# A pre-norm block on eight cores: group 0's first scores ahead of group 1's products, and the low-rank product taken from PSUM

## The chip, the cores and the metric

The kernel runs on the eight NeuronCores of one Trainium2 chip. Each core takes one sequence of the batch (2048 tokens of 512 features) and all the weights; the cores exchange nothing. The metric is the device time of the slowest core, in microseconds (us). The engines are named as in the profile: PE is TensorE (matrix products), DVE is VectorE, ACT is ScalarE, POOL is GpSimd, SP is SyncE, which here only issues DMA transfers.

## The reference

One transformer block with two kinds of attention and a quantised feed-forward layer:

```
x = x + attention(layernorm(x));  x = x + ffn(layernorm(x))

attention:  q, k, v = split(x @ qkv_w + qkv_b), 16 heads of 32
            local  = softmax over the 128 positions before a query, in blocks of 128
            pooled = mean of x over chunks of 32 rows (64 latents)
            rq = x @ rq_w + rq_b;  rk, rv = split(pooled @ rkv_w + rkv_b), 4 heads of 32
            remote = softmax(rq rk, only chunks before the query's) rv @ rout_w + rout_b
            gate = sigmoid(local @ gl_w + remote @ gr_w)
            return (gate * local + (1 - gate) * remote) @ out_w + out_b
ffn:        s = max|kernel| / 7;  w = clip(round(kernel / s), -8, 7) * s
            return x @ w + bias + (x @ a) @ b          a: 512 x 16, b: 16 x 512
```

The kernel adds the low-rank product a·b to the rounded weights once, so that the feed-forward layer is one product.

## The kernel before, in words

**Number format.** Large products run in float16 with every operand split into a high and a low half, three products for each pair (`three`, L551: high·high, high·low, low·high). Weights and activations are scaled by powers of two, found on the chip from their largest absolute values. That takes three rounds: DVE reduces the weights to maxima, PE transposes them (`turn_tops`), DVE takes the maximum (`gather_tops`), PE spreads it over the partitions (`spread_tops`), DVE computes the scales. Round 1 is for the query/key weights, round 2 for value, latent and remote weights, round 3 for output and feed-forward weights.

**Groups and steps.** The 2048 rows are 8 groups of 256. A group is 8 steps of local attention, each one block of 128 rows by 4 heads: `scores` (PE, L565 against the block before, into bank `ps_prev`, and L573 against its own block, into `ps_own`), `take_prev` (ACT, L906/L908), `combine` (DVE, L1496 puts in the own block's half, L1500 takes row maxima), `exps` (ACT, L917), `invert` (DVE, L1505), `normalise` (POOL, L1257), `turn` (PE transposes, L582, into `ps_pt`), `part` (DVE, L1512 and L1513), and, every second step for two steps, `attend` (PE, L597, into `ps_loc`). On PE the turn of a step comes two steps after its scores, its attend three or four after.

**What is laid over the steps.** While group g runs its steps, PE also computes the projections of group g+1 (`qk` in four chunks of 24 matmuls, `rq`, `latent_kv`), the values and latent attention of group g, and the remote, gate, output and feed-forward products of groups g-1 and g-2. The list `between` in PE's `body` says which goes into which step, and the lists `early`, `late` and `work` say it for ACT, POOL and DVE. Below, (g, s) is step s of group g, and "chunk n" is chunk n of the next group's query/key product. A chunk goes from PE to ACT (L951, to float32), DVE (L1587, the high half), POOL (L1189, the low half) and then by DMA from `qk_s` into the stacked operands `q_st` and `k_st` (`stack`, L477, 12 transfers each, issued by SP). Chunks 0 and 1 are queries, 2 and 3 keys. The first scores of a group wait for all 24 transfers.

**Order and buffers.** The order on each engine is written out by hand and kept by semaphores; no scheduler moves anything. Four PSUM banks `wide` are handed out in turn by the table `RING`: a product may start when the bank's user four places before has been read. `ps_prev`, `ps_own`, `ps_pt`, `ps_loc` belong to local attention.

**Around the start of group 0.** The call with g = -1 computes the scales, splits weights and projects group 0. The weight chain for feed-forward is: round 3, clip (DVE, L1439), round (L1445), add a·b (L1451), then split. In the kernel before a·b is computed ahead of group 0 in four products of 16 ranks (L533) and copied by ACT into `ys` and `yT`.

## Time and profile before

| | us |
|---|---|
| device time, 3 runs | 444.37, 457.53 (median), 460.47 |
| profiled execution, its own time | 446.0 |
| its span on the slowest core (core 7) | 444.2 |
| spans of the other cores | 440.0 to 443.0 |
| PE, DVE busy | 395.3 (89%), 390.2 (88%) |
| ACT, POOL busy | 284.2 (64%), 286.0 (64%) |
| chain that ended last | PE 76%, DVE 9%, ACT 7%, issue 3%, DMA 3%, POOL 2% |

The span runs from the first to the last instruction of a core. All times of rows are counted from its start. A row of the timeline gives the start, the duration, the engine, the source line, the operation, the tiles (output<-input), the shapes and, in brackets, how long the engine had been idle and what released it; an engine with a q behind its name is its queue issuing transfers. A matmul row's duration runs to its modelled end, so that rows of PE can overlap. PEclk is the share of TensorE's full clock that was granted: 1.00 is 2.4 GHz and 0.50 is 1.2 GHz.

### The profile page before, as it was taken

The numbers are of one execution on the slowest core, as the hardware profiler recorded it, in microseconds if no ns is written. First come the engines' busy times: TensorE is split into PE (matmuls) and PEld (weight loads), VectorE is DVE, ScalarE is ACT, GpSimd is POOL, SyncE is SP. The second block draws the span as 40 slices with busy tenths as digits, with TensorE's granted clock in tenths as the row PEclk, the third lists the DMA queues.
The fourth block names the chain that finished last, engine by engine and source line by source line (L and its number), as shares of the span: only waits on it lengthen the run. The fifth ranks groups of instructions, "written<-read, shape, count | busy, mean of one in ns | idle before, by whom it ended". The sixth has DMA issues, their size and how long they took to land.

```text
span 444.2 us, 11845 instructions; the slowest of 8 cores (440.0 to 444.2 us)
## 1 busy us (share of the span) xinstructions
PE 395.3 (89%) x4292; PEld 281.1 (63%) x4292; DVE 390.2 (88%) x837; ACT 284.2 (64%) x994; POOL 286.0 (64%) x277
## 2 busy tenths in 40 slices
PE   0384889759998999999999999999999999889895
PEld 0273568446874786578657866787668765645643
DVE  4697968999899999899989998999899869999862
ACT  1363648986786588548854786479557955697421
POOL 3973205573787778567866787578847763868632
PEclk9998588977999999999999999999999999999999
DMA  6988400335033422372337233823252334001001
GB/s 178 290 82 269 120 2 12 80 77 121 1 75 94 128 48 67 106 156 50 73 95 168 49 74 84 180 49 72 72 144 49 73 84 131 0 4 47 3 24 71
DMA packets 45896, 38.94 MB, mean 88 GB/s; under 512 B 29888, under 2 KB 30912, under 8 KB 45840
## 3 DMA queue, kind: packets, MB, share of 16 engines
q1 hardware_dynamic: 43872, 38.03, 35.0%
q8 instruction: 34, 0.56, 0.5%
q0 software_dynamic: 416, 0.17, 0.2%
q10 hardware_dynamic: 1552, 0.01, 0.2%
q14 instruction: 22, 0.18, 0.1%
HBM read 15.64 MB, written 4.19 MB: 45 GB/s over the span
## 4 chain that ended last, share of the span: by engine, by line
PE 76%; DVE 9%; ACT 7%; issue 3%; DMA 3%; POOL 2%; SPq 1%; DVEq 0%; ACTq 0%
PE wide L551 50%; PE ps_pt L582 6%; PE ps_loc L597 6%; PE ps_own L573 3%; DMA stage<-L_attn_qkv_w 3%; PE ps_prev L565 2%; PE wide L677 1%; PE wide L753 1%; DVE prob_t L1513 1%; ACT lat_s L978 1%; DVE prob L1496 1%; ACT qk_f L951 1%; ACT prob L917 1%; PE wide L700 1%; DVE prob_t L1512 1%
## 5 line engine op out<-in xcount | busy, mean ns | idle before, releaser
L1257 POOL TENSOR_TENSOR prob<-prob,pinv 128x512 f32<-128x512 f32 x64 | 66.8, 1043 | 75.2 <-DVE pinv L1505 75.2
L917 ACT ACTIVATE prob<-prob,ebias 128x128 f32<-128x128 f32 x256 | 100.0, 391 | 2.1
L551 PE MATMUL wide<-xT,wqk 128*128 128x256 f16 x768 | 94.7, 283 | 4.1 <-DVE wqk L399 4.1
L551 PEld LDWEIGHTS wide<-xT,wqk 128*128 128x128 f16 x768 | 77.3, 102 | 15.6 <-DVE wqk L399 4.1
L908 ACT ACTIVATE prob<-ps_prev 128x512 f32<-128x512 f32 x60 | 35.5, 592 | 58.3 <-PE ps_prev L568 58.3
L1189 POOL TENSOR_TENSOR qk_s<-qk_f,qk_s 128x512 f16<-128x512 f32 x32 | 38.2, 1195 | 31.1 <-DVE qk_s L1587 31.1
L1512 DVE TENSOR_TENSOR prob_t<-ps_pt,prev_t 128x512 f32<-128x512 f32 x64 | 43.0, 672 | 15.2 <-PE ps_pt L582 14.9
L917 ACT ACTIVATION_READ_ACCUMULATOR prob<-prob,ebias 128x1 f32 x256 | 47.9, 187 | 0.0
L1496 DVE COPY_PREDICATED prob<-own_mask,ps_own 128x512 f32<-128x512 int32 x64 | 46.5, 727 | 1.6 <-ACT prob L906 1.5
L551 PE MATMUL wide<-wv,xT 128*128 128x512 f16 x192 | 46.6, 394 | 0.0
L1500 DVE TENSOR_REDUCE negm<-prob 128x4 f32<-128x512 f32 x64 | 43.9, 686 | 2.2
L551 PE MATMUL wide<-wffn,yT 128*128 128x512 f16 x192 | 44.1, 379 | 0.9 <-ACT yT L935 0.9
L582 PE MATMUL ps_pt<-ident,prob 128*128 128x128 f32 x256 | 41.3, 285 | 2.5 <-POOL prob L1257 1.3
L1513 DVE TENSOR_TENSOR prob_t<-ps_pt,own_t 128x512 f32<-128x512 f32 x64 | 43.5, 680 | 0.0
L551 PE MATMUL wide<-wout,mT 128*128 128x512 f16 x192 | 42.9, 379 | 0.1
L951 ACT ACTIVATE qk_f<-wide,qkv_bias 128x256 f32<-128x256 f32 x64 | 26.6, 466 | 21.8 <-PE wide L551 21.8
L597 PE MATMUL ps_loc<-prob_t,vals 128*32 128x128 f32 x1024 | 36.9, 282 | 1.9 <-DVE prob_t L1513 1.9
L582 PEld LDWEIGHTS ps_pt<-ident,prob 128*128 128x128 f32 x256 | 28.7, 143 | 12.5 <-issue 7.6
L597 PEld LDWEIGHTS ps_loc<-prob_t,vals 128*32 128x32 f32 x1024 | 26.5, 112 | 12.1 <-issue 8.3
L551 PEld LDWEIGHTS wide<-wffn,yT 128*128 128x128 f16 x192 | 18.5, 98 | 21.7 <-ACT yT L935 1.2
L551 PEld LDWEIGHTS wide<-wout,mT 128*128 128x128 f16 x192 | 18.3, 98 | 21.1 <-POOL mT L1215 0.6
L551 PEld LDWEIGHTS wide<-wv,xT 128*128 128x128 f16 x192 | 18.4, 100 | 20.7 <-issue 3.0
(248 smaller groups left out, 848.4 us busy)
## 6 DMA issues: line engine op xcount, KB each, us to landing
q_st<-qk_s SPq DMA_DIRECT2D x96, 64.0 KB, 2.0
k_st<-qk_s SPq DMA_DIRECT2D x96, 64.0 KB, 2.0
xin<-L_attn_x SPq DMA_DIRECT2D x9, 512.0 KB, 5.1
y<-stage SPq DMA_DIRECT2D x16, 256.0 KB, 2.1
stage<-L_attn_x SPq DMA_DIRECT2D x7, 512.0 KB, 5.4
stage<-L_attn_qkv_w SPq DMA_DIRECT2D x4, 512.0 KB, 10.3
vals<-L_attn_qkv_w SPq DMA_DIRECT2D x1, 1024.0 KB, 17.1
prob_t<-L_attn_rkv_w SPq DMA_DIRECT2D x1, 512.0 KB, 12.8
```

What stands on the lines that cost most here:

```text
L551: mm = pe.matmul(outp, lhs(a, k), rhs(b, k), start=(t == 0), stop=(t == len(terms) - 1))
L582: mm = pe.transpose(ps_pt[:, h * P:h * P + P], prob[:, slot(g, s), h, :], ident[:])
L597: mm = pe.matmul(ps_loc[HD * h:HD * h + HD, c * P:c * P + P], vals[:, p, j + side, f:f + HD], prob_t[:, s % 2, side, h, :], start=(side == ...
L908: act.activation(dst, ps_prev[:], ACT.Copy).then_inc(prev_out, 1)
L917: ins = act.activation(prob[:, slot(g, s), h, :], prob[:, slot(g, s), h, :], ACT.Exp, scale=r_exp, bias=ebias[:, s % 2, h:h + 1], accum_ou ...
L951: ins = act.activation(qk_f[:, n % 2, u, :], ring_bank(g, "qk", n)[:, u * GTOK:u * GTOK + GTOK], ACT.Identity, bias=qk_bias[:, f:f + 1], s ...
L1189: pool.tensor_tensor(qk_s[:, 1, 2 * n:2 * n + 2, :], qk_f[:, n % 2], qk_s[:, 0, 2 * n:2 * n + 2, :], ALU.subtract).then_inc(qk_lo, 1)
L1257: pool.tensor_tensor(prob[:, slot(g, s)], prob[:, slot(g, s)], pinv[:, s % 2].unsqueeze(2).to_broadcast([P, HQ, P]), ALU.mult).then_inc(no ...
L1496: dve.copy_predicated(prob[:, slot(g, s)], own_mask[:].unsqueeze(1).to_broadcast([P, HQ, P]).bitcast(I32), ps_own[:].rearrange("p (h k) -> ...
L1500: dve.tensor_reduce(negm[:, s % 2], prob[:, slot(g, s)], AX_X, ALU.max, negate=True).then_inc(max_done, 1)
L1512: dve.tensor_tensor(prob_t[:, s % 2, 0], src, prev_t[:].unsqueeze(1).to_broadcast([P, HQ, P]), ALU.mult)
L1513: dve.tensor_tensor(prob_t[:, s % 2, 1], src, own_t[:].unsqueeze(1).to_broadcast([P, HQ, P]), ALU.mult).then_inc(pt_out, 1)
```

## The change

1. **Start of group 0.** The latent scores, the turn of the latent values and the first values of group 0 come ahead of its steps as before, but turn_x, pooling, chunk 0 and the latent keys of group 1 no longer do: they are laid over steps 0 to 2, and every later chunk comes one step later than in the other groups. A table `FIRST` gives the ring order for group 0.
2. **Low-rank product.** a is scaled on ACT (`scale_a`), a·b goes into ring banks two and two (after `rq` in step 6 of group 0, and in step 0 of group 1), and DVE adds it from PSUM to the rounded weights (`quantise_add`), without ACT's copies. The clip moves to step 4, the round to step 5.
3. **Work moved between engines, before group 0.** ACT instead of DVE makes the high halves of group 0's chunks and normalises group 1's rows. Three of the twelve `k_st` transfers of group 0 are issued by ACT. The second round of maxima comes ahead of chunk 2 and gives its first scales directly from PSUM. The gate weights move ahead of group 0, the third round's maxima into step 0.
4. **Splits of weights.** The remote weights are split in steps 2 and 3, the output weights in steps 5 and 6 (ACT) and 6 and 7 (POOL), one half each; the feed-forward weights in steps 0 and 1 of group 1 (ACT) and 1 and 2 (POOL).
5. **Small things.** 52 matmuls whose result nobody reads (12, 24 and 16 of 128x128 into `ps_own`) stand before and behind PE's waits ahead of group 0. `latent_kv` on DVE scales in one instruction and places the heads by a product with a mask, instead of four instructions of 32 rows.

```diff
+FIRST = [("ls", 0, 0), ("vt", 0, 0), ("v", 0, 0), ("xt", 0, 1), ("xt", 1, 1), ("pool", 0, 1), ("qk", 0, 1), ("kv", 0, 1),
+         ("qk", 1, 1), ("qk", 2, 1), ("v", 1, 0), ("qk", 3, 1), ("lt", 0, 0), ("rq", 0, 1),
+         ("ab", 0, 0), ("ab", 1, 0), ("lo", 0, 0), ("ab", 2, 0), ("ab", 3, 0)]
...
-        ring_uses = [(kind, n, g + of) for g in range(-1, NG - 1) for kind, n, of in RING
+                    "lo": lo_out, "rq": rq_out, "out": x2_done, "ab": w_ffn_done}
+        ring_uses = [(kind, n, g + of) for g in range(-1, NG - 1)
+                     for kind, n, of in (FIRST if g == 0 else RING)
...
+        def bias_of_x(pool, g):
+            after(pool, rstd1, g + 1)
+            pool.tensor_tensor(nbias[:], nmean[:], rstd[:, 0], ALU.mult).then_inc(nbias1, 1)
+        def norm_of_x_by_act(act, g):
+            act.wait_ge(nbias1, 1)
+            for j in range(GT_TILES):
+                act.activation(xin[:, j, :], xin[:, j, :], ACT.Identity, scale=rstd[:, 0, j:j + 1],
+                               bias=nbias[:, j:j + 1]).then_inc(xn1, 1)
+            after(act, pool_mm, g)
+            for j in range(GT_TILES):
+                after(act, xn1, GT_TILES * g + j + 1)
+                act.activation(xs[:, j, 0, :], xin[:, j, :], ACT.Copy).then_inc(xhi, 1)
...
-                    stack(k_st, (0, 1, 0), slice(NC, 2 * NC), k_stacked, g)
+                    stack(k_st, (0, 1, 0), slice(NC, 2 * NC), k_stacked, g, HQ if g >= 0 else HQ - 1)
...
             def a_times_b(k):
-                pe.wait_ge(a_copied, 1)
+                pe.wait_ge(a_scaled, 1)
                 pe.wait_ge(b_in, 16 * KC)
+                ring_free(pe, 0, "ab", k)
                 r = slice(HD * k, HD * k + HD)
-                pe.matmul(ab_banks[k][:], a_t[r], b_low[r], start=True, stop=True).then_inc(ab_mm, 1)
+                ring_done(pe.matmul(ring_bank(0, "ab", k)[:], a_t[r], b_low[r], start=True, stop=True), "ab")
...
-                    qk(g, 0), qk(g, 1), qk(g, 2)
+                    qk(g, 0), qk(g, 1)
                     turn_tops(1), spread_tops(1)
+                    qk(g, 2)
+                    turn_a()
                     qk(g, 3)
-                    turn_a()
-                    a_times_b(0), a_times_b(1)
-                    pe.wait_ge(ab_copied, 1)
-                    a_times_b(2), a_times_b(3)
+                    keep_warm(ps_own[:, 0:P], 12)
                     latent_kv(g), rq(g)
+                    keep_warm(ps_own[:, 0:P], 24)
                     return
                 if g == 0:
+                    latent_scores(g), latent_v_turn(g), values(g, 0)
+                    keep_warm(ps_own[:, 0:P], 16)
                     pe.wait_ge(consts, CONSTS)
-                    pe.wait_ge(ab_copied, KC)
-                    between[0](), between[1]()
-                    turn_tops(2)
+                    between = [
+                        lambda: turn_x(g, 0),
+                        lambda: (turn_x(g, 1), pool_rows(g)),
+                        lambda: (turn_tops(2), qk(g, 0), latent_kv(g)),
+                        lambda: (spread_tops(2), qk(g, 1)),
+                        lambda: qk(g, 2),
+                        lambda: (values(g, 1), qk(g, 3)),
+                        lambda: (latent_turn(g), rq(g), a_times_b(0), a_times_b(1)),
+                        lambda: latent_out(g),
+                    ]
                 for s in range(STEPS):
                     scores(g, p, s)
-                    if (g, s) == (0, 0):
-                        spread_tops(2)
-                    if g or s > 1:
-                        between[s]()
+                    if (g, s) == (1, 0):
+                        a_times_b(2), a_times_b(3)
+                    between[s]()
...
+            def stack_last_k():
+                act.wait_ge(qk_lo, NC)
+                for row, part in enumerate((0, 1, 0)):
+                    act.dma_start(k_st[HD * row:HD * row + HD, 0, HQ - 1, :, :],
+                                  qk_s[HD * (HQ - 1):, part, NC:2 * NC, :]).then_inc(k_stacked, 16)
...
+            def qk_high(g, n):
+                after(act, qk_out, 4 * (g + 1) + n + 1)
+                act.activation(qk_s[:, 0, 2 * n:2 * n + 2, :], qk_f[:, n % 2], ACT.Copy).then_inc(qk_hi, 1)
...
+                if g == 0:
+                    early[0:2] = [lambda: x_turned(g, 0), lambda: x_turned(g, 1)]
+                    late[1:6] = [lambda: None] + [lambda n=n: qk(g, n) for n in range(4)]
...
-                    qk(g, 0), qk(g, 1), qk(g, 2), qk(g, 3)
+                    qk(g, 0), qk_high(g, 0), qk(g, 1), qk_high(g, 1)
                     act.wait_ge(up_done, 2)
-                    high_half(act, "rkv"), high_half(act, "rq"), high_half(act, "v")
+                    high_half(act, "rkv"), high_half(act, "rq")
+                    qk(g, 2), qk_high(g, 2)
                     copy_a()
-                    copy_ab(0), copy_ab(1), copy_ab(2), copy_ab(3)
+                    qk(g, 3), qk_high(g, 3)
+                    high_half(act, "v")
+                    stack_last_k()
+                    act.wait_ge(scales_done, 2)
+                    load_scale(r_rq, s_rq), load_scale(r_rem, s_rem), load_scale(r_gate, s_gate)
+                    rq(g)
                     for n in range(2):
                         act.wait_ge(out_in, 32)
                         act.activation(wout[:, 0, n * HALF:n * HALF + HALF], w_out[n], ACT.Abs,
                                        accum_out=out_sum[:, n:n + 1]).then_inc(out_sums, 1)
-                    act.wait_ge(scales_done, 2)
-                    load_scale(r_rq, s_rq), load_scale(r_rem, s_rem), load_scale(r_gate, s_gate)
-                    rq(g)
-                    high_half(act, "rout")
-                    act.wait_ge(high_done["rout"], 1)
-                    scale_in_place(act, "rout", 0)
+                    norm_of_x_by_act(act, g + 2)
                     return
-                if g == 0:
-                    x_turned(g, 0), x_turned(g, 1)
                 for s in range(STEPS):
                     take_prev(g, p, s)
-                    if g or s > 0:
...
-            prepared = {(0, 5): [lambda: out_high(0), lambda: out_high(1), scale_ab],
-                        (1, 0): [lambda: ffn_high(0), lambda: ffn_high(1)]}
+            prepared = {(0, 2): [rout_high], (0, 4): [scale_a], (0, 5): [lambda: out_high(0)],
+                        (0, 6): [lambda: out_high(1)], (1, 0): [lambda: ffn_high(0)], (1, 1): [lambda: ffn_high(1)]}
...
+                if g == 0:
+                    early = [lambda: None, lambda: None, lambda: None, lambda: split_qk(g, 0), lambda: split_qk(g, 1),
+                             lambda: split_qk(g, 2), lambda: (split_x(g, 0), split_qk(g, 3)), lambda: split_x(g, 1)]
...
+                    second_maxima()
                     pooled_parts(g)
-                    second_maxima(0, 3)
-                    qk_high(g, 0)
-                    second_maxima(3, 7)
-                    qk_high(g, 1)
+                    gather_tops(1)
+                    second_ups()
+                    second_scales()
+                    low_half(dve, "rkv"), low_half(dve, "rq")
                     stats_x(g)
-                    qk_high(g, 2)
-                    gather_tops(1)
-                    take_tops(1)
-                    second_scales()
-                    qk_high(g, 3)
-                    norm_x(g)
-                    low_half(dve, "rkv"), low_half(dve, "rq"), low_half(dve, "v")
+                    dve.wait_ge(v_row_in, 16)
+                    dve.tensor_scalar(v_bias[:], v_bias[:], col(up, M), None, ALU.mult)
+                    low_half(dve, "v")
                     latent_kv(g)
-                    third_maxima()
+                    gate_weights()
                     dve.wait_ge(consts, CONSTS)
                     return
                 if g == 0:
-                    work[0](), work[1]()
-                    gather_tops(2)
+                    latent_v_turned(g), latent_mask(g), values(g, 0)
+                    work = [lambda: (third_maxima(), third_tops()),
+                            lambda: pooled_parts(g),
+                            lambda: gather_tops(2),
+                            lambda: (take_tops(2), qk_high(g, 0), latent_kv(g), stats_x(g)),
+                            lambda: (quantise_clip(), qk_high(g, 1), latent_invert(g)),
+                            lambda: (quantise_round(), qk_high(g, 2), norm_x(g)),
+                            lambda: qk_high(g, 3),
+                            lambda: (quantise_add(0), quantise_add(1), latent_parts(g))]
...
-            prepared = {(0, 0): [lambda: take_tops(2)], (0, 3): [third_scales], (0, 5): [quantise_clip],
-                        (0, 7): [gate_weights, quantise_round, quantise_add]}
+            prepared = {(0, 3): [third_scales], (0, 5): [lambda: values(0, 1)],
+                        (1, 0): [lambda: quantise_add(2), lambda: quantise_add(3)]}
...```

The order on PE where group 0 begins, before: `wide<-ident,xs` is turn_x, `wide<-pool,xs` the pooling, `wide<-wv,xT` the values, `wide<-xT,wqk` a chunk, `wide<-pooled,wrkv` the latent keys; the rows with k_st are the first scores.

```order
L606 MATMUL wide<-ident,xs 128x128 x16
L624 MATMUL wide<-pool,xs 128x4 x16
L551 MATMUL wide<-wv,xT 128x512 x12
L677 MATMUL wide<-rk_bd,rqT 128x256 x2
L738 MATMUL wide<-ident,rvT 128x128
L551 MATMUL wide<-xT,wqk 128x256 x24
L551 MATMUL wide<-pooled,wrkv 128x8 x24
L538 MATMUL ps_pt<-ident,amax 128x128
L565 MATMUL ps_prev<-k_st,q_st 128x128 x4
```

And now, from the latent scores to chunk 0 in step 2:

```order
L711 MATMUL wide<-rk_bd,rqT 128x256 x2
L771 MATMUL wide<-ident,rvT 128x128
L583 MATMUL wide<-wv,xT 128x512 x12
L550 MATMUL ps_own<-ident 128x128 x16
L597 MATMUL ps_prev<-k_st,q_st 128x128 x4
...
L640 MATMUL wide<-ident,xs 128x128 x8
...
L658 MATMUL wide<-pool,xs 128x4 x16
...
L570 MATMUL ps_loc<-ident,amax 128x128
L583 MATMUL wide<-xT,wqk 128x256 x24
L583 MATMUL wide<-pooled,wrkv 128x8 x24
L614 MATMUL ps_pt<-ident,prob 128x128 x4
```

The first scores move ahead of turn_x, pooling, chunk 0 and the latent keys, and the third round's transposition (L570) now stands in step 2, ahead of chunk 0.

The order on DVE in steps 5 to 7 of group 0, from the round to the additions of a·b: `qk_s<-qk_f` is the high half of a chunk (here 2 and 3), `vals` the second values, COPY_PREDICATED the combine of a step.

```order
L1512 TENSOR_SCALAR x2n<-x2n 128x1024
L1656 CAST qk_s<-qk_f 128x512
L406 TENSOR_SCALAR xin<-xin,meanvar,rstd 128x512 x2
...
L1664 SCALAR_TENSOR_TENSOR vals<-wide,scales,v_bias 128x512
L1565 COPY_PREDICATED prob<-own_mask,ps_own 128x512
L1569 TENSOR_REDUCE negm<-prob 128x4
L1656 CAST qk_s<-qk_f 128x512
...
L1565 COPY_PREDICATED prob<-own_mask,ps_own 128x512
L1569 TENSOR_REDUCE negm<-prob 128x4
L1519 SCALAR_TENSOR_TENSOR x<-x,wide 128x512 x2
```

Before, the last chunk's cast stood behind the combine of step 5, ahead of the second values, the rows' normalisation, the clip and the round; now it stands behind the combine of step 6 and behind all four of them.

## Rows read from the trace of the kernel before

**Rows 1.** The page: busy time of the engines, and TensorE's clock in 40 slices.

```profile
PE 395.3 (89%) x4292; PEld 281.1 (63%) x4292; DVE 390.2 (88%) x837; ACT 284.2 (64%) x994; POOL 286.0 (64%) x277
PEclk9998588977999999999999999999999999999999
```

**Rows 2.** Windows of core 7: stretch, length, busy us (instructions) of engines, clock, DMA.

```profile
90.00:100.00 10.00, 6.51 (x80) 4.86 (x81) 9.86 (x17) 7.96 (x31) 7.63 (x6) 0.75 0.31 73
150.00:200.00 50.00, 50.00 (x581) 37.30 (x580) 47.19 (x100) 33.45 (x131) 37.53 (x35) 1.00 0.40 94
```

**Rows 3.** Timeline of PE around group 0, start and duration first.

```profile
61.71 0.39 PE L565 MATMUL ps_prev<-k_st,q_st 96*128 96x128 f16 x4
65.60 5.33 PE L551 MATMUL wide<-xT,wqk 128*128 128x256 f16 x24
75.32 2.79 PE L551 MATMUL wide<-xT,wqk 128*128 128x256 f16 x24
96.39 0.39 PE L565 MATMUL ps_prev<-k_st,q_st 96*128 96x128 f16 x4
98.89 0.59 PE L624 MATMUL wide<-pool,xs 128*128 128x4 f16 x16 [1.87 <-POOL xs L389]
99.34 5.28 PE L551 MATMUL wide<-wv,xT 128*128 128x512 f16 x12
106.32 0.39 PE L565 MATMUL ps_prev<-k_st,q_st 96*128 96x128 f16 x4
111.52 0.39 PE L565 MATMUL ps_prev<-k_st,q_st 96*128 96x128 f16 x4
```

**Rows 4.** Windows of PE alone: busy, clock, DMA share, GB/s.

```profile
66.00:68.00 2.00, 2.00 (x12) 0.50 0.04 8
72.00:80.00 8.00, 7.93 (x102) 1.00 0.17 42
```

**Rows 5.** Timeline of SP's queue: the stacking transfers. Last, landing of `k_st` transfers.

```profile
33.70 8.30 SPq L477 DMA_DIRECT2D q_st<-qk_s  x12
43.24 7.30 SPq L477 DMA_DIRECT2D k_st<-qk_s  x12
86.16 7.31 SPq L477 DMA_DIRECT2D k_st<-qk_s  x12
...
DMA to landing us min/median/max: 1.9/2.0/2.4
```

**Rows 6.** Timeline before group 0: the value weights' split, one matmul group each.

```profile
42.83 2.00 ACT L394 ACTIVATE wv<-vals,up 128x2048 f16<-128x2048 f32 x1
45.05 1.22 PE L533 MATMUL ps_prev<-loc 32*128 32x512 f32 x1 [4.52 <-ACT loc L892]
46.13 1.06 PE L533 MATMUL ps_own<-loc 32*128 32x512 f32 x1
47.75 2.34 DVE L399 SCALAR_TENSOR_TENSOR wv<-vals,up,wv 128x2048 f16<-128x2048 f32 x1
415.08 1.28 PE L521 MATMUL ps_prev<-ident 128*128 128x128 f16 x20
```

**Rows 7.** Windows of DVE alone: busy (instructions), clock, DMA share, GB/s.

```profile
52.31:56.80 4.49, 4.41 (x9) 0.82 0.28 106
61.91:62.53 0.62, 0.58 (x2) 1.00 0.00 0
62.87:94.43 31.56, 28.77 (x68) 0.85 0.21 51
```

**Rows 8.** DVE from 62 to 104 us by form: count, busy us, mean ns, idle before.

```profile
L1439 DVE TENSOR_SCALAR x<-x,int 128x1024 f32<-128x1024 f32 x1 | 2.7, 2651 | 0.0
L1439 DVE TENSOR_SCALAR x2n<-x2n,int 128x1024 f32<-128x1024 f32 x1 | 1.6, 1643 | 0.0
L1565 DVE TENSOR_SCALAR rk_bd<-wide,scales,rkv_bias 32x8 f32<-32x8 f32 x4 | 1.1, 281 | 0.0
L1445 DVE TENSOR_SCALAR x<-x 128x1024 f32<-128x1024 f32 x1 | 0.7, 675 | 0.0
```

160 lines of the change are left out of this document (89 added, 71 removed).

## The prediction

> **What bounds the kernel now.** I read the page first: PE is busy for 89% of the span and DVE for 88%, and the granted clock is full nearly everywhere; its low slices lie in the first quarter [rows 1]. The windows then split the span. From 150 to 200 us PE is busy for 50.0 of 50 us at clock 1.00, with DVE at 47.2: there PE's work alone sets the time, and the change leaves that work as it is. From 90 to 100 us PE has 6.5 of 10 us at clock 0.75 while DVE has 9.9: the end of group 0 belongs to DVE [rows 2]. So the change can act only until PE is saturated. I put that point at the scores of step (1,2), at 111.52 us; what comes later there comes later at the end, us for us. The timeline of PE gives the marks: scores (0,0) at 61.71, (1,0) at 96.39, (1,1) at 106.32, (1,2) at 111.52 [rows 3].
>
> The same rows show TensorE's two levels. A chunk of 24 matmuls takes 2.79 us at full clock and 5.33 at 65.60, where the granted clock is 0.50, that is 1.2 GHz; ahead of it PE had done little but the short scores of three steps. The values at 99.34 take 5.28, behind a stretch in which PE was a third idle [rows 2 to 4].
>
> The sum is made against the profiled execution, 446.0 us with a span of 444.2. It lies 11.5 below the median of the three timed runs (457.53) and 1.6 above their lowest. 2% is about 9 us, what a measurement of this kernel can tell from no change.
>
> **Ahead of group 0: 11 us gained.** Two things release scores (0,0). The first is SP's queue. It is free for stacking at 33.7 whatever the engines do, since the loads ahead of it have not changed. Twelve `q_st` issues take 8.3 us, to 42.0. Nine of the twelve `k_st` issues are left on SP: 9/12 of 7.3 = 5.5, to 47.5, and the last lands at about 49 [rows 5]. The three on ACT are issued meanwhile, ahead of its `rq`. The second is the values' chain. The second round's maxima now stand ahead of chunk 2, so that I let chunk 3 end on PE at 38.0 (full clock) to 39.7 (partly at half), against 40.4. Then come ACT's eviction and cast, 1.4, its high half of the value weights, 2.0, DVE's low half, 2.34 [rows 6], the latent keys, 0.7, and on PE latent scores, turn and values, 4.0: 48.5 to 50.1. Sixteen unread matmuls at 1.28/20 = 0.064 each add 1.0 [rows 6]. I take scores (0,0) at 50.6 and the first combine 1.1 later, at 51.7, where before it stands at 62.87 [rows 7]. The copies of a·b, on PE's path before, are gone. The unread matmuls cost nothing elsewhere, since PE waits there.
>
> **DVE through group 0.** DVE's window from the combine of (0,0) to a point in step 6 is 31.6 us long, with 28.8 busy [rows 7]. The new order does the same there, and in addition:
> - the third round's maxima and the pooled halves, 4.4 [rows 7]
> - the third gather, 0.6 [rows 7]
> - the round, 2 x 0.675 = 1.35 [rows 8].
>
> It saves on the latent keys: four instructions, 1.1, become one and a product with a mask, one value instruction instead of two; -0.6, between 0 and -1.1 [rows 8]. The clip cost 2.7 + 1.6 = 4.3, but the round, of the same size, 1.35 [rows 8]. These are the bounds of the clip at its new place; I take 2.0, near the lower, since POOL has nothing to do in front of step 4's clip. The Trainium skill (SBUF — State Buffer, "Who interferes with whom") says that a VectorE operation in a two-port mode and a GpSimd operation shut each other out for a whole instruction; that would explain the spread, and by it a clip that met POOL again would cost 4.3 and the sum be 2.3 us more. Total: 28.8 + 4.4 + 0.6 + 1.35 - 0.6 - 2.3 = 32.2, and 0.5 of gaps.
>
> One wait is new. DVE's maxima end at 51.7 + 1.45 + 4.0 = 57.1. The combine of (0,1) stands behind them, and scores (0,2) behind that combine, at 57.8; PE has had nothing to do since about 55. Then come scores, transposition, chunk 0, latent keys and only then the turn of step 0: 0.9 + 0.3 + 5.33 (half clock, as at 65.60) + 0.75 + 0.6, to 65.7. DVE needs that turn at 61.2: 4.5 us of waiting. At full clock it would be 1.9. I take 4.6 for all waits.
>
> So the combine of (0,6) and the cast of chunk 3 end at 51.7 + 32.2 + 0.5 + 4.6 = 89.0.
>
> **The keys of group 1: the gain is lost here.** Chunk 3 now comes a step later, behind round, normalisation and second values. After its cast POOL needs 1.2, SP issues 12 transfers in 7.3 with the last landing 2.0 after its start, 8.7 in all [rows 5]: 89.0 + 1.2 + 8.7 = 98.9, and scores (1,0) at 99.0. Before, the same transfers began at 86.16 and scores (1,0) came at 96.39. DVE would be ready for (1,0) at about the same time by its own work: part, combine (0,7), two additions, latent halves and another part after 89.0 make 6.4, plus a wait for PE, whose first a·b waits for the ring bank of the second values.
>
> **From scores (1,0) to (1,2).** PE has been idle for some 4 us, so it starts at half clock: scores 1.0, a·b twice 2.1 (45.05 to 47.19 [rows 6]), pooling 0.6, values 3.7 (between 2.75 and 5.28 [rows 3]), attends 1.1, turn 0.6: 9.1, to 108.1. Before, this took 9.9. Then the latent scores wait for a ring bank that holds a·b, and DVE frees it only after its part behind that turn: 1.3 + 0.7 = 2.0, against 0.7 of scores that hide it. PE waits 1.3. The rest of the step is the 4.7 of before (5.2 from 106.32 to 111.52, less the scores), to 108.1 + 2.0 + 4.7 = 114.8.
>
> **Sum.** 114.8 - 111.5 = +3.3: 446.0 + 3.3 = 449.3, so **449 us**. The other moves cost nothing: ACT's splits in steps 2 to 6 lie in its free time (8.0 busy of 10 [rows 2]); POOL's too (7.6 of 10); moved high halves ahead of group 0 lie beside PE's chunks, and without that cover would cost 0.5 us each on the values' chain.
>
> **Rivals.**
> - **The early start carries through** (faster). If the keys land before DVE is done with step 7 and PE stays at full clock, group 0 takes as long as before, and the first combine's 11.2 us stay: 435. For it: scores (0,0) really have 11 us of air. Against: 4.4 + 0.6 + 1.35 of DVE work come into the group, and chunk 3 a step later. 8%.
> - **Nothing lost, nothing won.** Full clock in chunk 0 (-2.6), values' chain at its lower end (-1.1), clip at 1.35 (-0.65), values (1,0) at full clock (-0.95): 449.3 - 5.3 = 444. 25%.
> - **The ring of banks and a cold PE** (slower). The first a·b in step 6 waits for `values` (0,1), the last thing in DVE's step 5. Behind it in PE's queue stand two attends, turn (0,4) and scores (0,7). From the point at which the second values end later than 88 us, PE's idle time at half clock, and not the transfers, sets (1,0). With the clip at 4.3 (+2.3), latent keys unchanged (+0.6), chunk 3 of group 0 at half clock (+1.3), values (1,0) wholly so (+1.6) and one more chunk at half clock on the way (+2.5) it is 449.3 + 8.3 = 458; any more and it passes 2%. 17%.
> - **The change does not do what it says:** k transfers on ACT do not land earlier, or scores (0,0) wait for something else until 55. Then all shifts by 4, to 453, inside the range.
>
> **Numbers.** My forecast of 446 to 455 has 50%, the rivals 8, 25 and 17. The predicted time is 449. Downward the range goes to 444, and 2.5 lower since PE's later waits in group 1 may shrink and single executions differ (444.37 against 446.0): 441. Upward it takes in 458 and some of the spread of the timed runs, whose median lies 11.5 above the profiled one: 461. Faster by over 2% (under 437): 8%; within 2%: 75%; slower (over 455): 17%.
>
> **What would show it.** Right: scores (0,0) near 51; PE idle ahead of scores (0,2), then a chunk of over 5 us at clock 0.50; SP's second `k_st` block beginning near 90; scores (1,0) near 99 released by that transfer; L711, the latent scores of group 1, waiting for DVE's L1519. Wrong: `k_st` beginning before 86, or scores (1,0) released by DVE or ACT; chunk 0 in 2.8 us; scores (1,2) before 110. If (1,2) came as I say and the end did not, PE would not be the bound behind it.

## The result

The changed kernel takes 453.0 us (median of four runs, 451.8 to 455.3; the profiled run 452.7, its span 451.0). Against the kernel before on the same chip its ratio is 1.0215, with an interval of 1.0142 to 1.0288. Timed again in five rounds it is 453.7 against 445.6 us: **1.0187, interval 1.0155 to 1.0219**. So it is some 8 us slower. Some executions of these kernels run several per cent longer, among them the 457.5 and 460.5 us of the kernel before, and the ratios compare the others. The forecast was 449, a ratio within 2% and 3.3 us slower; the range of 441 to 461 held the time, but the loss is more than twice the sum's.

The page of the changed kernel shows little of it (it answers to [rows 1]): DVE 85% for 88%, PE 88% for 89%, and the low slices of the clock in the first quarter again.

```profile
PE 398.3 (88%) x4344; PEld 283.5 (63%) x4344; DVE 382.5 (85%) x819; ACT 284.5 (63%) x997; POOL 288.0 (64%) x278
...
PEclk9999888968999999999999999999999999899999
...
PE 68%; DVE 13%; issue 7%; DMA 4%; POOL 3%; SPq 3%; ACT 2%; DVEq 0%; ACTq 0%; POOLq 0%
```

The timeline tells more. These are rows of TensorE on the slowest core, core 6, from group 0 to the point at which PE's work alone sets the pace (start, duration, what, and in brackets the idle time ahead with its releaser); they answer to [rows 3]:

```profile
51.12 0.38 PE L597 MATMUL ps_prev<-k_st,q_st 96*128 96x128 f16 x4 [1.30 <-DMA k_st<-qk_s]
...
57.70 0.61 PE L605 MATMUL ps_own<-k_st,q_st 96*128 96x128 f16 x4 [3.18 <-DVE prob L1565]
...
58.32 4.14 PE L583 MATMUL wide<-xT,wqk 128*128 128x256 f16 x24
62.29 0.75 PE L583 MATMUL wide<-pooled,wrkv 128*128 128x8 f16 x24
62.90 0.64 PE L614 MATMUL ps_pt<-ident,prob 128*128 128x128 f32 x4
...
98.70 0.58 PE L597 MATMUL ps_prev<-k_st,q_st 96*128 96x128 f16 x4 [5.74 <-issue]
...
99.67 2.08 PE L563 MATMUL wide<-ys,loc 32*128 32x512 f32 x4
...
102.13 4.38 PE L583 MATMUL wide<-wv,xT 128*128 128x512 f16 x12
...
107.94 0.39 PE L597 MATMUL ps_prev<-k_st,q_st 96*128 96x128 f16 x4
...
110.17 1.10 PE L711 MATMUL wide<-rk_bd,rqT 128*128 128x256 f32 x4 [1.59 <-DVE x2n L1519]
...
114.92 0.39 PE L597 MATMUL ps_prev<-k_st,q_st 96*128 96x128 f16 x4
```

Scores (0,0) start at 51.1, released on this core by the `k_st` transfer; on six of this trace's eight cores they stand without a gap behind the sixteen unread matmuls, the end of the values' chain. At 57.70 the other half of scores (0,2) has waited 3.18 us for the combine that stands behind the maxima, and chunk 0 behind it takes 4.14, part of it at half clock. At 98.70 scores (1,0) come after 5.74 us without work. The page names no releaser there; the queue of SP and the chain to it on DVE and GpSimd do. Cast of chunk 3, its split, the transfer, in order of time on the same core:

```profile
88.08 0.42 DVE L1656 CAST qk_s<-qk_f 128x512 f16<-128x512 f32 x1
88.58 1.16 POOL L1241 TENSOR_TENSOR qk_s<-qk_f,qk_s 128x512 f16<-128x512 f32 x1 [1.37 <-DVE qk_s L1656]
89.76 7.47 SPq L506 DMA_DIRECT2D k_st<-qk_s  x12
```

The last of twelve is issued at 97.2 and scores (1,0) follow at 98.7, 8.9 us behind the transfer's start. Before, that transfer began at 86.16 [rows 5] and scores (1,0) came 10.2 us later (median 10.5): there TensorE went from the turn ahead of them straight into them, so its own work set them, and in the median the transfer had 1.6 us to spare (kernel before, core 7):

```profile
95.92 0.63 PE L582 MATMUL ps_pt<-ident,prob 128*128 128x128 f32 x4 [0.73 <-DVE prob_t L1513]
96.39 0.39 PE L565 MATMUL ps_prev<-k_st,q_st 96*128 96x128 f16 x4
```

The windows of the changed kernel (stretch, length, busy us and instructions of PE, PEld, DVE, ACT, POOL, then the granted clock) show how cold PE comes out of the wait: 0.57 through scores, low-rank pair and values, with PE busy all along.

```profile
92.00:98.00 6.00, 0.96 (x8) 0.42 (x4) 4.73 (x10) 2.68 (x11) 4.24 (x4) 0.77 0.41 102
98.70:106.50 7.80, 7.79 (x45) 3.25 (x49) 1.80 (x4) 4.53 (x12) 0.12 (x1) 0.57 1.04 149
```

**Where the 8 us are.** The table has the starts of the scores as medians over the eight cores, before and changed, from two traces each (us):

| mark | before | changed | the forecast's marks: read on core 7 before, forecast for changed |
|---|---|---|---|
| scores (0,0) | 59.4, 58.6 | 50.3, 50.4 | 61.7, 50.6 |
| scores (1,0) | 93.8, 93.0 | 98.3, 98.4 | 96.4, 99.0 |
| scores (1,2) | 107.5, 107.3 | 114.7, 114.9 | 111.5, 114.8 |
| last matmul | 437.4, 436.7 | 445.9, 445.5 | |

By stretch, changed less before, and in brackets the forecast: to scores (0,0) -8.7 (-11.1); from there to (1,0) +13.6 (+13.7); to (1,2) +2.4 (+0.7); to the end +1.3 (0). Together +8.6 (+3.3).

### The profile page after: what moved, and what is told of

It is laid out like the page before. It is cut to its first block, busy times and chain, and to the rows that moved or that the text cites. A ratio compares the mean times of both kernels' runs of the same rounds, so it can differ in the third digit from the quotient of the medians.

```text
span 451.0 us, 11936 instructions; the slowest of 8 cores (445.8 to 451.0 us)
## 1 busy us (share of the span) xinstructions
PE 398.3 (88%) x4344; PEld 283.5 (63%) x4344; DVE 382.5 (85%) x819; ACT 284.5 (63%) x997; POOL 288.0 (64%) x278
## 4 chain that ended last, share of the span: by engine, by line
PE 68%; DVE 13%; issue 7%; DMA 4%; POOL 3%; SPq 3%; ACT 2%; DVEq 0%; ACTq 0%; POOLq 0%
PE wide L583 42%; PE ps_pt L614 7%; PE ps_loc L631 6%; SPq L506 3%; PE ps_prev L597 3%; PE ps_own L605 3%; DMA stage<-L_attn_qkv_w 2%; PE wide L711 2%; DVE prob L1565 2%; DVE prob_t L1582 1%; PE wide L786 1%; DVE qk_s L1656 1%; DMA y<-stage 1%; DMA k_st<-qk_s 1%; DVE prob_t L1581 1%
## 5 line engine op out<-in xcount | busy, mean ns | idle before, releaser
L583 PE MATMUL wide<-xT,wqk 128*128 128x256 f16 x768 | 93.1, 280 | 4.1 <-DVE wqk L427 4.1
L583 PEld LDWEIGHTS wide<-xT,wqk 128*128 128x128 f16 x768 | 76.6, 101 | 15.3 <-DVE wqk L427 4.2
L960 ACT ACTIVATE prob<-ps_prev 128x512 f32<-128x512 f32 x60 | 35.5, 592 | 67.6 <-PE ps_prev L600 67.6
L1241 POOL TENSOR_TENSOR qk_s<-qk_f,qk_s 128x512 f16<-128x512 f32 x32 | 39.5, 1234 | 34.2 <-DVE qk_s L1656 28.8
L1565 DVE COPY_PREDICATED prob<-own_mask,ps_own 128x512 f32<-128x512 int32 x64 | 46.2, 722 | 7.8 <-ACT prob L960 4.5
L583 PE MATMUL wide<-wv,xT 128*128 128x512 f16 x192 | 48.2, 404 | 0.0
L1569 DVE TENSOR_REDUCE negm<-prob 128x4 f32<-128x512 f32 x64 | 43.9, 686 | 2.2
L583 PE MATMUL wide<-wffn,yT 128*128 128x512 f16 x192 | 44.1, 379 | 0.9 <-ACT yT L987 0.9
L614 PE MATMUL ps_pt<-ident,prob 128*128 128x128 f32 x256 | 41.3, 284 | 3.0 <-POOL prob L1309 2.6
L583 PE MATMUL wide<-wout,mT 128*128 128x512 f16 x192 | 42.9, 379 | 0.1
L614 PEld LDWEIGHTS ps_pt<-ident,prob 128*128 128x128 f32 x256 | 28.3, 142 | 13.1 <-issue 7.1
L583 PEld LDWEIGHTS wide<-wv,xT 128*128 128x128 f16 x192 | 19.1, 103 | 22.5 <-issue 5.9
L597 PE MATMUL ps_prev<-k_st,q_st 96*128 96x128 f16 x256 | 25.5, 223 | 8.3 <-issue 6.9
L583 PEld LDWEIGHTS wide<-wffn,yT 128*128 128x128 f16 x192 | 18.5, 98 | 21.7 <-ACT yT L987 1.2
```

Source lines behind the costliest of these rows:

```text
L583: mm = pe.matmul(outp, lhs(a, k), rhs(b, k), start=(t == 0), stop=(t == len(terms) - 1))
L597: pe.matmul(ps_prev[:, h * P:h * P + P], q_st[:, p, h, c, j * P:j * P + P], k_st[:, kp, h, c, kj * P:kj * P + P], start=(h == 0), stop=Fal ...
L614: mm = pe.transpose(ps_pt[:, h * P:h * P + P], prob[:, slot(g, s), h, :], ident[:])
L960: act.activation(dst, ps_prev[:], ACT.Copy).then_inc(prev_out, 1)
L1241: pool.tensor_tensor(qk_s[:, 1, 2 * n:2 * n + 2, :], qk_f[:, n % 2], qk_s[:, 0, 2 * n:2 * n + 2, :], ALU.subtract).then_inc(qk_lo, 1)
L1565: dve.copy_predicated(prob[:, slot(g, s)], own_mask[:].unsqueeze(1).to_broadcast([P, HQ, P]).bitcast(I32), ps_own[:].rearrange("p (h k) -> ...
```

## Experiments

Each is a timed kernel; "changed" is the changed kernel. Marks are medians over the cores. Stretches are given since the first chunk starts up to 2 us apart on the cores of one trace, and since scores (0,0) stand at 48.8 to 49.4 in experiments 1, 3, 4, 5 and 9 and at 50.3 in the changed kernel, although the code up to there is the same: some 1 us of such a kernel's time need not be its edit's. By time alone experiments 2 to 6 and 9 are not told from the changed kernel, as their intervals overlap its 1.0155 to 1.0219; what is said of them rests on the marks.

**The kernel before, a second trace.** No edit.

> The kernel before, unchanged, for a second trace. My sum took scores (1,2) of before at 111.5 us, the slowest core of its trace, while the eight cores' median there is 107.5. If that core was late for reasons of its own (its loads landed 1.3 us later than the median's, and TensorE stood at half clock through its values (1,0)), the second trace has its median of scores (1,2) again at 107 to 108 and the slowest core, another one perhaps, late at another place. Rival (the last core is always late at scores (1,0) to (1,2)): the slowest core again has scores (1,2) 3 to 4 us behind the median.

It took 445.9 us. The median of scores (1,2) is 107.3 again. The rival is right as well: the slowest core, now core 3, has them at 110.4, 3.1 behind. But core 7, which gave the forecast its 111.5, is at the median this time:

```profile
59.98 0.39 PE L565 MATMUL ps_prev<-k_st,q_st 96*128 96x128 f16 x4
...
94.39 0.63 PE L565 MATMUL ps_prev<-k_st,q_st 96*128 96x128 f16 x4
...
97.02 4.04 PE L551 MATMUL wide<-wv,xT 128*128 128x512 f16 x12
...
107.70 0.39 PE L565 MATMUL ps_prev<-k_st,q_st 96*128 96x128 f16 x4
```

It is 1.7 earlier at (0,0) than in [rows 3], and its values (1,0) take 4.04 where they took 5.28 (5.28 on five cores of the first trace and on four of this one). A mark of one core in one run carries some 4 us that belong to the run.

**The changed kernel, again.**

> The changed kernel once more, timed beside the kernel before in five rounds, since its first ratio of 1.0215 was taken against six or seven runs of before at 443 to 445 us and the single-edit experiments on it (1.012 to 1.017) suggest that it stands nearer to 1.017. Expected 1.016 to 1.021; by its marks, the end 8.5 to 9.2 us behind that of before in the median core and 7 in the slowest. Its first mark to scores (1,0), which chip and run set apart by up to 1.3 us through the landing of the first loads, is 48.1 us in the first trace; if the loss is of the kernel and not of the run it is 47.5 to 48.5 again.

Measured: 1.0187; scores (0,0) to (1,0) 48.0 again; last matmul 8.8 us behind before's in the median. The loss is the kernel's.

**Experiment 1: the chunks back one step.** In all four engines; on DVE the clip, the round and the third scales go one step earlier with them. TensorE's list in short:

```diff
-    lambda: turn_x(g, 0),
-    lambda: (turn_x(g, 1), pool_rows(g)),
-    lambda: (turn_tops(2), qk(g, 0), latent_kv(g)),
+    lambda: (turn_x(g, 0), turn_x(g, 1), pool_rows(g)),
+    lambda: (qk(g, 0), turn_tops(2), latent_kv(g)),
     lambda: (spread_tops(2), qk(g, 1)),
     lambda: qk(g, 2),
-    lambda: (values(g, 1), qk(g, 3)),
+    lambda: qk(g, 3),
+    lambda: values(g, 1),
```

> The changed kernel with one part undone: group 1's rows and query/key chunks stand in group 0's steps 0, 1, 2, 3, 4 again instead of 0-1, 2, 3, 4, 5 (TensorE, ScalarE, VectorE and GpSimd alike; clip and round of the feed-forward weights, and the third scales, go one step earlier with them). Theory 1 (the chunks laid one step later make the cast of chunk 3 late, and with it the transfer that scores (1,0) wait for): the cast of chunk 3, 88.1 us in the changed kernel's slowest core, comes at about 81; the k_st transfer starts near 83 instead of 90; scores (1,0), 98.3 in the median core, start at 92 to 93, where TensorE's own work of step 7 ends, and the idle 5.7 us ahead of them falls under 1. The kernel takes 447 to 448 us, a ratio to the kernel before of 1.000 to 1.01. Rival (VectorE is full from 52 to 96 us whatever the order, so that the work of the steps only changes places): scores (1,0) move by less than 2 us, the kernel takes 451 to 453 us. Rival (third maxima): chunk 0 now lies under the maxima, TensorE doesn't idle before scores (0,2), but VectorE is as late as before.

Measured: 440.9 us, ratio 0.9907 (0.9878 to 0.9937), **0.9% faster than the kernel before**. Scores (0,0) to (1,0) take 38.5 us for 48.0. Theory 1 had the direction; the gains that it stated (cast at 81, scores (1,0) at 92 to 93, 447 us) were all too small. TensorE and the transfer on core 7:

```profile
51.78 2.79 PE L583 MATMUL wide<-xT,wqk 128*128 128x256 f16 x24 [0.71 <-ACT xT L979]
...
78.30 7.30 SPq L506 DMA_DIRECT2D k_st<-qk_s  x12
...
87.12 0.51 PE L597 MATMUL ps_prev<-k_st,q_st 96*128 96x128 f16 x4 [1.04 <-issue]
...
98.64 1.10 PE L711 MATMUL wide<-rk_bd,rqT 128*128 128x256 f32 x4 [1.59 <-DVE x2n L1518]
```

Chunk 0 now lies under the maxima and runs at full clock, 2.79 for 4.14 (on the changed kernel's eight cores 4.1 to 4.9), so that DVE has its turn when it wants it; chunk 3 is cast at 76.1 us, and in the median the transfer is 10.5 us earlier. Scores (0,2) still wait for the maxima, but TensorE has a chunk to do meanwhile. As chunks, clip and round moved together, the experiment doesn't say what each is worth.

**Experiment 2: four maxima ahead of group 0.**

```diff
+    third_maxima()
     latent_v_turned(g), latent_mask(g), values(g, 0)
-    work = [lambda: (third_maxima(), third_tops()),
+    work = [lambda: third_tops(),
```

> The changed kernel with one move: the four maxima over the feed-forward and low-rank tables (1.21 + 1.21 + 0.28 + 0.68 us of VectorE) go from step 0 of group 0 to before group 0's latent work, where VectorE waits 1.55 + 0.85 + 2.55 us for others; only the two 0.15 us maxima over sums stay in step 0. Theory 2 (the maxima in step 0 hold VectorE, TensorE's scores (0,2) wait for it, and all of VectorE's work to the cast of chunk 3 is 3.4 us later for them): scores (0,2) start about 3 us earlier, cast of chunk 3 at 85 instead of 88.1, scores (1,0) at 95 to 96 instead of 98.3, the kernel 2.5 to 3.5 us faster than the changed one, some 450 us, ratio to before 1.013. Rival (VectorE has 3.3 us of idle time after step 0 in which it waits for chunk 0, turn (0,0) and a prob tile, and takes the lateness up there): scores (1,0) move by less than 1 us and the time is the changed kernel's.

Measured: 1.0121 (1.0058 to 1.0184); scores (0,0) to (1,0) 44.4 for 48.0, -3.6, of which 3.3 reach (1,2). Of the 3.4 us of work none is seen ahead of the first combine, which still waits 0.39 us (core 3):

```profile
44.79 1.22 DVE L1388 TENSOR_REDUCE ffn_max<-x 128x1 f32<-128x1024 f32 x1 [1.92 <-DMA x2n<-L_ffn_kernel]
...
51.11 0.73 DVE L1565 COPY_PREDICATED prob<-own_mask,ps_own 128x512 f32<-128x512 int32 x1 [0.39 <-ACT prob L958]
...
53.85 2.79 PE L583 MATMUL wide<-xT,wqk 128*128 128x256 f16 x24
```

**Experiment 3: the cast of chunk 3 one place earlier.**

```diff
-    lambda: (quantise_round(), qk_high(g, 2), norm_x(g)),
-    lambda: qk_high(g, 3),
+    lambda: (quantise_round(), qk_high(g, 2), norm_x(g), qk_high(g, 3)),
+    lambda: None,
```

> The changed kernel with one move: VectorE casts chunk 3 of group 1 at the end of step 5's work (behind the normalisation) instead of behind combine (0,6), and GpSimd splits it in step 5 as well, ahead of splitting x. ScalarE wrote that chunk at 83.1 us and the cast came at 88.1. Theory 1 (scores (1,0) wait for the k_st transfer and that for the cast alone): the cast comes at about 84.8 to 85, the transfer starts at 86.5 to 87 instead of 90, scores (1,0) at 95 to 95.5 in the median core instead of 98.3, and the kernel is about 3 us faster than the changed one (450 us). Rival (the turn and the attend ahead of it set scores (1,0) once the transfer is earlier): step 7's work on TensorE ends at 93 or, with normalise (0,4) 1.2 us later on GpSimd, 94, so 3 us is nearly all that there is. Rival (group 1 waits for the low-rank product anyway): scores (1,0) earlier, scores (1,2) unmoved.

Measured: 1.0126 (1.0054 to 1.0198); scores (0,0) to (1,0) 44.4, -3.6, and TensorE's wait shrinks by as much (core 6):

```profile
82.47 0.42 DVE L1656 CAST qk_s<-qk_f 128x512 f16<-128x512 f32 x1
...
84.15 7.48 SPq L506 DMA_DIRECT2D k_st<-qk_s  x12
...
93.09 0.38 PE L597 MATMUL ps_prev<-k_st,q_st 96*128 96x128 f16 x4 [2.14 <-issue]
```

That settles theory 1: nothing but the cast and its split was moved; the transfer starts 3.6 us earlier behind scores (0,0) in the median, and scores (1,0) are 3.6 earlier with it.

**Experiment 4: the last additions ahead.**

```diff
     combine(g, p, s)
+    if (g, s) == (1, 0):
+        quantise_add(2), quantise_add(3)
...
-    (1, 0): [lambda: ffn_high(0)], (1, 1): [lambda: ffn_high(1)]
+    (1, 0): [lambda: ffn_high(0), lambda: ffn_high(1)]
```

> The changed kernel with the last two additions of the low-rank product (VectorE, 1.27 us) moved ahead in step (1,0), from behind its last work to right behind combine (1,0), where VectorE waits 3.8 us for the values; and ScalarE's high half of the second feed-forward block moved from the end of step (1,1) to the end of (1,0), where ScalarE idles 4.4 us. Theory 4/5 (the ring bank held by these products keeps latent scores (1,1) waiting 1.59 us, and the high half at 114.8 keeps take_prev (1,2) 1.5 us): the wait ahead of the latent scores falls to under 0.2 us, take_prev (1,2) comes right behind its scores, scores (1,0) stay at 98.3, scores (1,2) start at 113.2 instead of 114.7, the kernel is 1.5 to 2.5 us faster than the changed one. Rival (both lie beside waits of others): scores (1,2) move by less than 0.5 us, the time stays.

Measured: 1.0130 (1.0063 to 1.0198). Scores (1,1) to (1,2) take 5.2 us for 7.0, as in the kernel before, and (1,2) to (2,0) 32.6 for 33.6, again as before. Rows of TensorE, DVE and ACT on core 4:

```profile
100.27 1.28 DVE L1519 SCALAR_TENSOR_TENSOR x2n<-x2n,wide 128x512 f32<-128x512 f32 x2 [0.37 <-PE wide L563]
...
102.32 1.13 ACT L422 ACTIVATE wffn<-x2n,up 128x1024 f16<-128x1024 f32 x1
...
107.32 1.08 PE L711 MATMUL wide<-rk_bd,rqT 128*128 128x256 f32 x4
...
112.48 0.60 ACT L960 ACTIVATE prob<-ps_prev 128x512 f32<-128x512 f32 x1 [0.47 <-PE ps_prev L600]
```

In the changed kernel the same high half stood at 114.77, and with the rescaling behind it held the prob tile of (1,2) to 117.00, 2.1 us behind its scores (core 6):

```profile
114.77 1.15 ACT L422 ACTIVATE wffn<-x2n,up 128x1024 f16<-128x1024 f32 x1
115.95 1.15 ACT L433 ACTIVATE x2n<-x2n,up 128x1024 f32<-128x1024 f32 x1
117.00 0.58 ACT L960 ACTIVATE prob<-ps_prev 128x512 f32<-128x512 f32 x1
```

**Experiments 5, 9 and 10: TensorE kept at full clock.** 56 unread matmuls in the wait ahead of scores (1,0), then 100, then 100 with experiment 4's edit:

```diff
+    if (g, s) == (1, 0):
+        after(pe, prev_out, STEPS * g)
+        keep_warm(ps_prev[:, 0:P], 56)
     scores(g, p, s)
```

> The changed kernel with 56 more unread matmuls ahead of scores (1,0), into a bank whose last reader they wait for, where TensorE waits 5.7 us for the k_st transfer. Theory 3 (part of the loss is that TensorE comes out of this wait at its half clock: scores 0.58 for 0.39, the low-rank pair 2.08, values (1,0) 4.38 for 2.75 us): scores (1,0) start as before them, relative to scores (0,0), the values take 2.8 to 3.5 us, and scores (1,1) come 1.5 to 2.5 us earlier. If that carries, scores (1,2) and the end are as much earlier and the kernel is 1.5 to 2 us faster than the changed one. Rival (VectorE's chain through the last additions of the low-rank product is the bound in step (1,0) to (1,1)): that chain follows turn (0,7) and so TensorE, and moves with it, unless it is ScalarE or VectorE that are the later ones; then the wait ahead of the latent scores of (1,1) grows from 1.6 us by what the values lost, and scores (1,2) move by less than 0.5.

> The fifth experiment with 100 unread matmuls ahead of scores (1,0) instead of 56. The 56 took 3.29 us and ended 3.7 to 5 us before the k_st transfer released the scores; the values behind still took 4.1 us. A hundred end at about 99, on some cores a little behind the transfer. Theory 3 (the half clock behind the wait costs 1.5 to 2 us of the path): the a·b pair takes about 1.1, the values 2.75 us, scores (1,1) come 2.5 us earlier relative to scores (0,0) than in the changed kernel, less what the unread matmuls overrun (0 to 1 us); scores (1,2) as much. Rival (VectorE's additions and the latent scores' wait set (1,2)): scores (1,1) earlier, L711's wait longer, scores (1,2) unmoved within 0.5 us.

> The same with the fourth experiment's edit (last two additions and ScalarE's second high half moved ahead in step (1,0)). If both costs are real and separate, from scores (1,0) to (1,2) it takes 14.9 (the fourth experiment) less about 2 us, 12.5 to 13.5, near the 12.0 of the version with three edits, and the time is 2 us under the fourth experiment's ratio of 1.013: 1.008 to 1.010. If the half clock's price was hidden, it is the fourth experiment's 14.9 and 1.013 again.

With 56 the ratio is 1.0172 (1.0145 to 1.0199), not told from 1.0187: they end 3.2 to 5.0 us ahead of scores (1,0), and behind that idle time the pair takes 2.08 and the values 4.1 to 4.6 us. A hundred end 0.8 to 2.4 us ahead of them. The first rows are of core 5, the last two of core 2, where the unread matmuls ended 2.1 us ahead:

```profile
91.72 5.75 PE L550 MATMUL ps_prev<-ident 128*128 128x128 f16 x100
...
98.51 0.38 PE L597 MATMUL ps_prev<-k_st,q_st 96*128 96x128 f16 x4 [1.04 <-issue]
...
99.07 1.13 PE L563 MATMUL wide<-ys,loc 32*128 32x512 f32 x4
...
100.54 2.75 PE L583 MATMUL wide<-wv,xT 128*128 128x512 f16 x12
...
106.96 1.10 PE L711 MATMUL wide<-rk_bd,rqT 128*128 128x256 f32 x4 [1.59 <-DVE x2n L1522]
...
97.94 2.08 PE L563 MATMUL wide<-ys,loc 32*128 32x512 f32 x4
100.39 4.67 PE L583 MATMUL wide<-wv,xT 128*128 128x512 f16 x12
```

On six cores scores (1,0) to (1,1) take 6.2 us for 9.5; on cores 1 and 2 they take 9.3, with pair and values as before, although on cores 3 and 4 matmuls that ended 2.2 and 2.4 us ahead did help. The wait ahead of L711 stays at 1.59, as DVE's additions hang on the turn behind those values; the ratio is 1.0141 (1.0115 to 1.0167). With the additions moved too, (1,0) to (1,1) to (1,2) are 6.2 and 5.2 us (7.9 and 5.2 on core 2) and the ratio 1.0103 (1.0063 to 1.0143). So up to scores (1,2) the half clock (3.3 us) and the ring of banks (1.8) are two separate prices. They do not both reach the end: with both edits steps (1,6) and (1,7) take 13.9 us where they take 12.4 with one.

One us was lost on the way: in all three, scores (1,0) came 0.9 to 1.3 us later behind the start of the transfer than without the matmuls. It went into SP's queue. One of the twelve issues takes 1.2 to 2.0 us on every core where the others take 0.62 (in the changed kernel only two cores of the first trace have such an issue, of 1.3), so that the block is longer and the scores follow its end as before. The cause of that is open. Core 5 of the changed kernel, then of the one with 100:

```profile
86.06 7.30 SPq L506 DMA_DIRECT2D k_st<-qk_s  x12
...
88.73 8.26 SPq L506 DMA_DIRECT2D k_st<-qk_s  x12
```

**Experiment 6: without the 52 unread matmuls ahead of group 0.** The three calls with 12, 24 and 16 are left out.

> The changed kernel without the 12 + 24 + 16 unread matmuls ahead of group 0. My sum put them at no cost and no use, beside waits of TensorE. By that, scores (0,0) and all later marks move by less than 0.5 us and the ratio to the changed kernel is 1.00. Rival (they keep the clock up for what follows them, the latent work and scores (0,0)): without them scores (0,0) or chunk 0 at step 2 are later by up to 1.5 us, of which VectorE's maxima hide most, so the end is at most 1 us later.

Measured: 1.0138 (1.0107 to 1.0168), which just overlaps the changed kernel's 1.0187. No stretch of it is more than 0.5 us longer; chunk 0 takes 4.9 us in the median for 4.7. They bring nothing here. The sixteen take 1.06 us, and in the changed kernel's first trace six cores have scores (0,0) directly behind them, so there they do cost about that; the prediction's sum had them there at 1.0, which the expectation above forgets. Scores (0,0) stand 1.2 earlier than in the changed kernel, but as early in kernels that have the 52, so the time doesn't settle it.

**Experiments 7 and 8: versions.** The edits of 1, 2 and 4 together; and on top, for the ring bank and the transfer:

```diff
-    lambda: (quantise_round(), qk_high(g, 2), latent_invert(g)),
-    lambda: (qk_high(g, 3), norm_x(g)),
+    lambda: (quantise_round(), qk_high(g, 2), latent_invert(g), qk_high(g, 3)),
+    lambda: (values(g, 1), norm_x(g)),
```

with GpSimd's split of chunk 3 behind normalise (0,3).

> Three edits on the changed kernel together: group 1's work back one step (the first experiment), the four maxima ahead of group 0's latent work (the second) and the last two additions with ScalarE's high half moved ahead in group 1 (the fourth). Their marks against the changed kernel, each relative to its own scores (0,0), were -9.6, -3.7 and -0.5 us at scores (1,0), and -10.3, -3.4 and -1.7 at scores (1,2). If the maxima still lie on VectorE's path once the chunks are back (VectorE then has one wait, 0.2 us, between steps 1 and 6), scores (1,0) stand at 84.5 to 85.5 where the first experiment has 87.7, scores (1,2) at 98.5 to 100, and the kernel takes 436 to 437.5 us, 0.98 of the kernel before. Rival (the k_st transfer is by then no longer what scores (1,0) wait for, but TensorE's own work through turn (0,6), with its 1.8, 1.3 and 1.7 us of waits in steps 4 to 6): scores (1,0) gain 1 us or less, and the kernel takes 438 to 439.5.

> The version with three edits, and two more: VectorE casts chunk 3 at the end of step 4 (ScalarE has it at 70.4 us, the cast stood at 76.2) and GpSimd splits it behind normalise (0,3); and the second values of group 0 are evicted at once in step 5, ahead of the normalisation, so that the ring bank of the low-rank product comes free 3 us earlier (TensorE waits 1.65 us for it). If scores (1,0) wait for the k_st transfer alone (78.4 us start, 85.9 last issue, about 2 to land, scores at 88.5), the transfer starts behind that of q_st at 76 to 77 and scores (1,0) are 1.3 to 2 us earlier: 86.5 to 87; TensorE's own work, without the 1.65 us wait and not at half clock behind it, ends at 85 to 86. Then the kernel takes 438 us, 0.983 to 0.986 of before. Rival (TensorE's work behind the wait for the turn of (0,3), which now comes later on GpSimd, is the bound): scores (1,0) unmoved within 0.5 us, the time that of the version with three edits, 0.988.

The first: 439.6 us, **0.9878** (0.9852 to 0.9905). Scores (0,0) to (1,0) take 38.9 us, no less than in experiment 1. The transfer does start 0.8 us sooner behind scores (0,0), but on seven of eight cores TensorE comes to scores (1,0) without idle time: its own work sets them now, as the rival said, and edit 2 brings nothing. From there to (1,2) it is 12.1 for 15.7, as the ring's wait is gone and on those seven cores the values run at full clock (2.75). The second: 439.0 us, **0.9852** (0.9827 to 0.9877), the first stretch 36.5 us. On seven cores TensorE waits 1.1 to 1.2 us for the transfer again, their values take 4.0 to 5.2, and (1,0) to (1,2) is back up to 13.0. Its values on DVE, the pair of the ring without a wait, its transfer and scores (1,0) on core 3:

```profile
76.66 0.74 DVE L1664 SCALAR_TENSOR_TENSOR vals<-wide,scales,v_bias 128x512 f32<-128x512 f32 x1
...
79.39 1.13 PE L563 MATMUL wide<-ys,loc 32*128 32x512 f32 x4
...
76.47 7.30 SPq L506 DMA_DIRECT2D k_st<-qk_s  x12
...
85.28 0.38 PE L597 MATMUL ps_prev<-k_st,q_st 96*128 96x128 f16 x4 [1.07 <-issue]
```

Its last matmul is 6.8 us ahead of before's; the two versions' intervals overlap.

## Why the prediction was wrong, step by step

- **What bounds the kernel:** right in kind. Group 0's end is DVE's, and behind (1,2) PE carries a shift to the end, but for 1.3 us in the median.
- **Ahead of group 0, "11 us gained":** the new mark was right (50.6; measured 50.3 and 51.1 on the core shown), the gain was not: 8.7. The old mark, 61.71, is core 7's, 2.7 behind the median of two traces. What sets the new one was as forecast on six cores, the values' chain with the unread matmuls behind it; on the core shown it was the transfer, forecast to land at 49 and landed at 51.
- **DVE through group 0:** forecast 32.2 of work and 5.1 of waits and gaps to the cast of chunk 3 at 89.0; from the first combine at 52.27 (51.7) it was 32.1 of work and 4.2 of idle time, and the cast ended at 88.5. The clip took 1.5 and not 2.0. The maxima ended at 57.0 (57.1), chunk 0 took 4.14 on core 6 (5.33), and DVE waited 2.86 for the turn where I had 4.5. So the end is met partly by luck: a later start and shorter waits cancel.
- **The keys of group 1:** transfer at 89.8 (90), scores (1,0) at 98.7 (99.0). Experiment 3 shows that the place of the cast alone is worth 3.6 us, and experiment 1 that undoing the later step, with clip and round, is worth 9.5 of the 13.6 us. The other 4.1 are not taken apart; experiment 8 has 2.0 of them back.
- **From (1,0) to (1,2):** forecast 9.1 + 6.7; measured 9.5 + 7.0. The wait ahead of L711 is 1.59 (1.3), and the values take 4.38 on core 6 (3.7). But before, the same stretch is 14.0 in the median and not core 7's 15.1, so the term is +2.4 and not +0.7. Experiments 4 and 9 price its two parts.
- **The sum, "114.8 - 111.5 = +3.3": this step failed.** 114.8 was measured as 114.9; 111.5 was a mark of the slowest core in one trace, 2.4 us behind the median at (0,0) and 4.0 at (1,2). Its late loads (first chunk at 23.1, median 21.8) account for 1.3 of that at most, its cold values of 5.28 it shares with four other cores, and the rest of its lateness stays open. Against the median's 107.4 the same working gives +7.4. I had built the new times from durations and queue times, which hold on any core, and subtracted a time that held for one core in one run.
- **"What comes later there comes later at the end, us for us":** 1.3 us short in the medians. Experiment 4 takes back 0.9 of it: from scores (1,4) to (1,6) the kernel before takes 9.5 us, the changed one 10.3, and experiment 4, with ACT's high half and the additions moved, 9.5 again (experiment 7, with the same edit, 10.0). I had costed these moves at nothing. On the two cores of the forecast this step missed by more: there scores (1,2) stood at 111.5 and 114.9, +3.4 as forecast, and the last matmul came 329.2 us later before and 332.8 after. Core 6 was at the median at (1,2) and became the slowest behind it. By the prediction's own last sign (the mark right, the end not) PE isn't all that bounds that stretch.
- **Rivals.** "A cold PE and the ring" was priced from the latest times of all parts; the cold clock and the ring were both there, at 3.3 and 1.8, and were in the main forecast's working too; the second values ended at 86.8 us, ahead of the 88 from which that rival counts, and the transfer set (1,0). "The early start carries through" needed the chunks where they had been: in experiment 1 the scores are 9.8 us earlier than before at (0,0), 5.7 at (1,0), 4.0 at (1,2) and 3.0 at the end.

The chance of 17% for slower by over 2% and 75% for within 2% straddles what came: 1.9%, which this many runs do tell from no change.

## What to carry to other kernels

Take both sides of a difference from the same kind of mark: the median over cores, not the slowest core, whose lateness belongs partly to the run, and need not be the same core's at the next mark. When a start is moved ahead, fill the hole that a long operation on the next engine makes with work that doesn't need it, or the start is given back; here moving the chunks one step, the first of them under the maxima, with clip and round, decided between 1.9% slower and 0.9% faster. Where a group's first scores wait for a transfer, the last cast ahead of it goes to the earliest place at which its input exists, ahead of anything with slack (3.6 us here); once TensorE has no idle time ahead of those scores, as in experiment 7, more of that brings nothing.
